# Four key and value units moved out of layer 1's attention, with its mask added by TensorE

## The chip, the cores and the metric

The kernel runs on all eight cores of one Trainium2 chip, the same program on each, with a sixteenth part of the batch per element: every core holds two batch elements (tokens 128, width 256) from the first layer to the last and writes its own output. Its time is that of the slowest core, in device microseconds. Each core has TensorE (PE, matrix products), VectorE (DVE), ScalarE (ACT), GpSimd (POOL) and SyncE (SP), which issues the transfers; the engines run their own instruction lists and wait for each other by semaphores.

## The reference, cut to what matters

Four layers in a row, each a cross-attention to the same context; two of them carry an MLP. Shapes: x and context are 16 x 128 x 256, in float32.

```python
x = L0(x, ctx)            # attention over the 128 rows, 16 heads, softmax, output product, residual
x = L1(x, ctx, mask)      # layer norm, 16 heads of 16 columns
                          # scores = q k / 4; scores = where(mask, scores, lowest float)
                          # softmax, values, output product, residual; layer norm, MLP 256-1024-256, residual
x = L2(x, ctx, ctx)       # twice: layer norm, 16 heads of 128 columns with one extra key and value, residual
                          # keys = ctx @ wk + bk,  values = ctx @ wv + bv   (256 x 2048 each)
                          # then layer norm, MLP, residual
x = L3(x, ctx, mask)      # 32 heads in 8 groups, residual, layer norm
```

The keys and values of L2's two attentions depend on the context alone. They are two times two products of 256 rows by 256 x 2048, and the kernel computes them ahead of L2, in pieces.

## The kernel before, in words

**Stages.** One program, in phases that meet at barriers of all engines: layer 0 (`layer0_phase`, to 105.9 us in the profiled core), layer 1's attention (`heads_phase`, named l1, 106.1 to 144.1), layer 1's MLP (`mlp_phase`, named m1, to 164.3), the two wide attentions of layer 2 (`wide_phase`, with a gap of a residual and a layer norm between them near 211 to 215), its MLP, and layer 3 (`grouped_heads_phase`). In a phase each engine has its own function, and its instructions stand in the order in which that function writes them, step by step (`STEPS`). A phase also opens the next one: the pieces called `opening` or `following` are instructions of the next phase, put into steps of this one. The waits of an instruction are on semaphores which other engines raise.

**Precision.** Most products split both sides into a high and a low part in float32r and add three products (`mm3`, L44; before it ScalarE rounds the high part, GpSimd or VectorE subtracts it for the low part). Some products take plain float32 (L929 is one). `keep_busy` (L52) issues filler products on TensorE that nobody reads.

**Key and value units.** `KeyValues` cuts layer 2's keys and values into 32 units: two layers, eight pairs of heads, keys (even unit) and values (odd unit). Two units, a pair's keys and values, are a chunk c. For a chunk SyncE loads 512 KB of raw weights (L195) and two rows of 256 numbers, each spread over 128 partitions (128 KB, L200): the value bias and the extra value. For a unit ScalarE rounds the weights (`act_hi`, L209), GpSimd subtracts (`pool_lo`, L220), TensorE does twelve products (`pe_sum`, through L44), and VectorE (L260, L267) or ScalarE (L250) adds a bias and sets the result (`dve_set`, `act_set`). For each chunk GpSimd also subtracts one row from the other into a buffer of its own, `vb` (L226), and VectorE adds that to the values (L260). SyncE's two row loads of chunk c wait for chunk c-2's subtraction.

```python
if c >= 2:
    sp.wait_ge(self.s_vb, c - 1)
for n in range(2):
    row = self.d["l2_vrows"][layer, n:n + 1, m * 2 * P:(m + 1) * 2 * P]
    sp.dma_start(self.rows[:, c % 2, n], row.to_broadcast([P, 2 * P]))...
```

24 units (`EARLY`) are made in layer 0; units 24 to 31 in layer 1, one in each of its first steps and two at its end (`kv_at`). Buffers of the raw weights, of the rows and of the split weights are reused in turn, so loads, splits and sums wait on each other.

**Layer 1's attention.** 16 heads in four units of 128 x 1024 scores. TensorE makes scores (L1310), VectorE scales them and adds the mask (L1251), VectorE takes the maximum of each row of a head (L1275), GpSimd subtracts it (L1179), TensorE turns the result (L1344, 128 x 128 transposes), ScalarE takes the exp (L1219), TensorE multiplies with the values (L1367). Units 2 and 3 use queries that are made in the steps themselves (L1053). VectorE makes the mask from bytes at the stage's start (L1246).

**Layer norms.** VectorE computes mean and variance, GpSimd takes the root in a few small instructions (L865, L885, L888), VectorE normalises (L896), TensorE turns (L902).

**The MLP and its neighbours.** In m1 SyncE loads layer 2's first query and output weights behind the MLP's own (L97, four loads of 512 KB); ScalarE splits the first of them (L2189) among the MLP's activations. The MLP's last products (L2071) are followed by three fillers, a wait for the residual, nine fillers, and then the layer norm's turns. The gap between the wide attentions has four and nine fillers in the same places.

## Time and profile before

| what | value |
|---|---|
| time, median of 3 runs | 346.79 us (338.17 to 353.82) |
| time of the profiled execution | 335.96 us |
| span of its slowest core | 334.4 us (cores 331.4 to 334.4) |
| TensorE busy | 290.7 us, 87% |
| VectorE, ScalarE, GpSimd busy | 53%, 54%, 51% |
| layer 1's attention, profiled core | 106.1 to 144.1 us |

The span is what the profiler saw of the program on one core; the time lies a little above it. Shares of busy time are means over stages with different limits: a stage is read by its own rows. In a timeline a row has the start in us, the busy time in us, engine, line, operation, output and inputs, shapes, the number of instructions in the row, and in brackets how long the engine sat idle just before and what ended that.

### The profile page before, as it was taken

To read this page: it belongs to the slowest core of one execution; us is meant where nothing else is said; L and a number is where in the kernel's file an instruction comes from. 1 tells how busy PE (TensorE), PEld (TensorE's weight loads), DVE (VectorE), ACT (ScalarE), POOL (GpSimd) and SP (SyncE) were. 2 spreads that over 40 slices of the span, in tenths; PEclk is the share of its full clock that TensorE was granted. 3 is DMA by queue.
4 is the path that set the end of the run, shared out by engine and by line. 5 is a ranking of instruction groups with operands and counts; after the bars stand their busy time and mean duration, and the time that the engine had idled before them with its cause. 6 is when DMAs were issued, how large, how long until landed. Compare 5 with 4: busy or idle time off the path is not lost. (4 is left out here: it accounts for less than half of the span.)

```text
span 334.4 us, 7908 instructions; the slowest of 8 cores (331.4 to 334.4 us)
## 1 busy us (share of the span) xinstructions
PE 290.7 (87%) x2390; PEld 258.3 (77%) x2390; DVE 175.7 (53%) x360; ACT 181.8 (54%) x428; POOL 171.0 (51%) x176
## 2 busy tenths in 40 slices
PE   4599998798979999899788999889998889899792
PEld 4487776576869988878688998779997779887561
DVE  1658768743454642523554554456454441489915
ACT  4545757664533656436267787158868266326330
POOL 3133347954622897710256776258756526047601
PEclk9959999999969999999999999999999999999997
DMA  4753535563550335332492432023231240000000
GB/s 104 190 171 96 104 124 151 106 183 95 138 147 18 94 86 154 125 48 86 133 139 95 126 124 66 2 63 129 65 126 19 112 143 0 2 0 2 3 0 31
DMA packets 14535, 30.12 MB, mean 90 GB/s; under 512 B 2720, under 2 KB 9248, under 8 KB 13984
## 3 DMA queue, kind: packets, MB, share of 16 engines
q1 hardware_dynamic: 14496, 29.63, 32.4%
q8 instruction: 21, 0.34, 0.5%
q14 instruction: 18, 0.15, 0.2%
HBM read 29.36 MB, written 0.26 MB: 89 GB/s over the span
## 5 line engine op out<-in xcount | busy, mean ns | idle before, releaser
L2359 ACT ACTIVATE l_probs<-l_psS,l_peak 128x129 f32<-128x129 f32 x64 | 23.1, 369 | 15.0 <-DVE l_peak L2398 14.9
L2324 POOL TENSOR_TENSOR l_probs<-l_probs,l_rden 128x256 f32<-128x256 f32 x32 | 19.6, 611 | 22.9 <-DVE l_rden L2418 22.4
L552 ACT ACTIVATE l_probs<-l_psT 128x1024 f32<-128x1024 f32 x16 | 16.4, 1022 | 15.7 <-PE l_psT L789 15.7
L2193 POOL TENSOR_TENSOR l_w_odd<-stage,l_w_odd 128x512 fp32r<-128x512 f32 x16 | 20.5, 1279 | 6.0 <-ACT l_w_odd L2189 5.8
L2398 DVE TENSOR_REDUCE l_peak<-l_psS 128x2 f32<-128x258 f32 x32 | 13.6, 426 | 17.6 <-PE l_psS L2483 17.4
L2497 PE MATMUL l_psA<-l_probsT,kv_v 128*128 128x128 f32 x128 | 20.0, 278 | 2.6 <-ACT l_probsT L2368 2.5
L220 POOL TENSOR_TENSOR kv_w_odd<-stage,kv_w_odd 128x512 fp32r<-128x512 f32 x11 | 14.1, 1286 | 14.5 <-ACT kv_w_odd L209 14.5
L2407 DVE TENSOR_SCALAR l_q_t<-l_psW,l_bq 128x256 f32<-128x256 f32 x32 | 15.5, 483 | 11.0 <-PE l_psW L44 9.9
L648 DVE TENSOR_REDUCE l_peak<-l_psS 128x4 f32<-128x1024 f32 x16 | 19.4, 1214 | 2.7 <-PE l_psS L775 2.7
L44 PE MATMUL l_psW<-hT,w_shared 128*128 128x256 f32 x132 | 20.6, 294 | 0.3 <-DVE hT L1587 0.3
L2413 DVE SCALAR_TENSOR_TENSOR l_attT<-l_psA,l_cols,l_attT 128x256 fp32r<-128x256 f32 x32 | 15.3, 478 | 10.1 <-ACT l_attT L2352 10.1
L1646 POOL TENSOR_TENSOR l_s_sb<-l_s_sb,l_peak 128x1024 f32<-128x1024 f32 (+1 forms) x8 | 14.3, 1790 | 11.1 <-DVE l_peak L1737 11.1
L2497 PEld LDWEIGHTS l_psA<-l_probsT,kv_v 128*128 128x128 f32 x128 | 16.9, 191 | 3.8 <-issue 3.8
L2483 PE MATMUL l_psS<-kv_k,l_q_t 128*128 128x129 f32 x128 | 19.7, 276 | 0.1
L220 POOL TENSOR_TENSOR hT<-stage,hT 128x512 fp32r<-128x512 f32 x8 | 10.3, 1285 | 15.2 <-ACT hT L209 15.2
L44 PEld LDWEIGHTS l_psW<-hT,w_shared 128*128 128x128 f32 x132 | 16.9, 189 | 0.9 <-issue 0.4
L2483 PEld LDWEIGHTS l_psS<-kv_k,l_q_t 128*128 128x128 f32 x128 | 16.9, 190 | 0.7 <-issue 0.7
L2193 POOL TENSOR_TENSOR w_shared<-stage,w_shared 128x512 fp32r<-128x512 f32 x12 | 15.4, 1281 | 2.6 <-ACT w_shared L2189 2.5
L2071 PE MATMUL m_psO<-stage,m_y 128*128 128x256 f32 x64 | 15.9, 379 | 0.0
L2352 ACT ACTIVATE l_attT<-l_psA,l_cols 128x256 fp32r<-128x256 f32 x32 | 15.1, 472 | 1.4 <-PE l_psA L2497 1.4
L44 PE MATMUL l_psW<-hT,l_w_odd 128*128 128x256 f32 x96 | 15.3, 295 | 0.5 <-POOL l_w_odd L2193 0.5
L44 PE MATMUL l_psO<-w_shared,l_attT 128*128 128x256 f32 x96 | 15.3, 295 | 0.0
(291 smaller groups left out, 818.6 us busy)
## 6 DMA issues: line engine op xcount, KB each, us to landing
stage<-in_l_kv SPq DMA_DIRECT2D x16, 512.0 KB, 4.4
stage<-in_l_qo SPq DMA_DIRECT2D x16, 512.0 KB, 5.1
kv_rows<-in_l_vrows SPq DMA_DIRECT2D x32, 128.0 KB, 4.4
stage<-in_m_w SPq DMA_DIRECT2D x4, 1024.0 KB, 5.4
stage<-in_l_w SPq DMA_DIRECT2D x2, 512.0 KB, 8.6
stage<-in_l_w SPq DMA_DIRECT2D x2, 256.0 KB, 5.6
l_rows<-in_l_rows SPq DMA_DIRECT2D x1, 384.0 KB, 4.5
kv_v<-in_l_w SPq DMA_DIRECT2D x1, 320.0 KB, 3.8
```

Of the source, the lines that this page charges most:

```text
L44: ins = pe.matmul(out, lhs(a), rhs(b), start=first and n == 0, stop=last and n == len(terms) - 1)
L220: pool.tensor_tensor(self.w(n, 1), self.raw(n), self.w(n, 0).bitcast(F32), ALU.subtract).then_inc(self.s_lo, 1)
L552: act.activation(probs[:, m:m + 2], psT[:, :, :].rearrange("p h (k q) -> p h k q", k=LB), ACT.Exp, scale=SCALE).then_inc(expd, 1)
L648: dve.tensor_reduce(peak[:, n % 2, 2 * half:2 * half + 2].rearrange("p h q -> p (h q)"), psS[:, :, :].rearrange("p h (q k) -> p (h q) k", ...
L2071: ins = pe.matmul(psO[:, b * D:(b + 1) * D], y[:, n, b * P:(b + 1) * P], w_raw[:, c:c + D], start=n == 0 and b == 0, stop=n == FT - 1 and ...
L2193: return eng.tensor_tensor(half_of(weight(j % 2, 1, part, 0, PART), half), raw_part(j, part, half), half_of(weight(j % 2, 0, part, 0, PART ...
L2324: pool.tensor_tensor(p, p, rden[:, h % 2].rearrange("p (b a) -> p b a", a=1) .to_broadcast([P, GROUP, P]), ALU.mult).then_inc(normed, 1)
L2359: ins = act.activation(probs[:, h % 2, b], psS[h % 2][:, b, 0:KEYS], ACT.Exp, bias=peak[:, h % 2, b:b + 1], accum_out=den[:, h % 2, b:b + 1])
L2407: dve.tensor_scalar(q_t[:, h % (LEAD + 1)], psum("q", h)[:, 0:TOK], SCALE, bq[:, layer, m:m + 1], ALU.mult, ALU.add)\
L2413: dve.scalar_tensor_tensor(attT[:, 1, c % QH], psA[c % 2][:, 0:TOK], col(c, C_EV), attT[:, 0, c % QH].bitcast(F32), ALU.add, ALU.subtract) ...
L2483: ins = pe.matmul(psS[h % 2][:, b, 0:KEYS], q_t[:, h % (LEAD + 1), b * P:(b + 1) * P], kv.k[:, h, b], start=True, stop=True)
L2497: ins = pe.matmul(psA[c % 2][:, b * P:(b + 1) * P], kv.v[:, c // H, b, c % H * P:(c % H + 1) * P], probsT[:, c % 2, b * P:(b + 1) * P], st ...
```

## The change

The units of layer 1 become fewer. A new number `LATE` = 28 parts the units: 0 to 23 stay in layer 0, 24 to 27 in layer 1 (at its steps 0 and 1, and two at its end), 28 and 29 go behind the last product of m1, and 30 and 31 into the gap between the wide attentions. In both places they replace filler products. The four late units are plain float32 products (`pe_sum_raw`): raw weights from a buffer of their own (`late_raw`) by a plain copy of the turned context (`cF`), with no rounding and no split. Layer 0 makes that copy in two new opening uses ("f"), two transposes on TensorE and one copy on ScalarE each, at steps 8 and 9.

The buffer `vb` is gone: GpSimd subtracts in place in the rows' own buffer (`pool_bias`), and SyncE's row loads of chunk c wait until the values of chunk c-2 are set. The raw weights and rows of chunks 14 and 15 are loaded in m1.

In layer 1, TensorE adds the mask: ahead of a unit's scores two products of 512 columns, a 128 x 128 constant `share` (1/128) by the mask, start the sum. VectorE takes the maximum straight from the scores, and VectorE subtracts; GpSimd's subtraction goes, and the scale goes into the exp.

```diff
+    LATE = 28
...
+        if n >= self.LATE:
+            return self.late_raw[:, n - self.LATE]
...
+        if 2 * c >= self.LATE:
+            to = self.late_raw[:, 2 * c - self.LATE:2 * c - self.LATE + 2].rearrange("p a n -> p (a n)")
+        else:
+            if c >= 2:
+                sp.wait_ge(self.s_lo, 2 * c - 2)
+            at = self.RAW_AT + c % 2 * 2 * self.UNIT
+            to = self.stage.raw[:, at:at + 2 * self.UNIT]
+        sp.dma_start(to, self.d["l2_kv"][c]).then_inc(self.s_in[c % 2], 16)
         if c >= 2:
-            sp.wait_ge(self.s_lo, 2 * c - 2)
-        at = self.RAW_AT + c % 2 * 2 * self.UNIT
-        sp.dma_start(self.stage.raw[:, at:at + 2 * self.UNIT], self.d["l2_kv"][c]).then_inc(self.s_in[c % 2], 16)
-        if c >= 2:
-            sp.wait_ge(self.s_vb, c - 1)
+            self.wait_set(sp, 2 * c - 3)
...
-            c = n // 2
-            pool.wait_ge(self.s_rows_in[c % 2], c // 2 * 32 + 32)
-            if c >= 2:
-                self.wait_set(pool, n - 4)
-            pool.tensor_tensor(self.vb[:, c % 2], self.rows[:, c % 2, 0], self.rows[:, c % 2, 1], ALU.subtract)\
-                .then_inc(self.s_vb, 1)
+            self.pool_bias(pool, n // 2)
+
+    def pool_bias(self, pool, c):
+
+        pool.wait_ge(self.s_rows_in[c % 2], c // 2 * 32 + 32)
+        pool.tensor_tensor(self.rows[:, c % 2, 0], self.rows[:, c % 2, 0], self.rows[:, c % 2, 1], ALU.subtract)\
+            .then_inc(self.s_vb, 1)
...
+    def pe_sum_raw(self, pe, n, ps):
+
+        pe.wait_ge(self.s_in[n // 2 % 2], n // 4 * 16 + 16)
+        cF, w = self.shared.cF, self.raw(n)
+        for i in range(2):
+            out = ps[:, i * 2 * P:(i + 1) * 2 * P]
+            for c in range(KT):
+                at = c * 2 * P
+                if n % 2:
+                    ins = pe.matmul(out, cF[:, i, c], w[:, at:at + 2 * P], start=c == 0, stop=c == KT - 1)
+                else:
+                    ins = pe.matmul(out, w[:, at + i * P:at + (i + 1) * P], cF[:, :, c], start=c == 0, stop=c == KT - 1)
+        ins.then_inc(self.s_sum, 1)
...
-                              self.vb[:, n // 2 % 2].rearrange("p (a n) -> p a n", a=1).to_broadcast([P, GROUP, 2 * P]),
+                              self.rows[:, n // 2 % 2, 0:1].to_broadcast([P, GROUP, 2 * P]),
...
-    opening = {-5: ("c", 0), -4: ("p0", 0), -3: ("p1", 0), -2: ("c", 1), -1: ("v", 0), 1: ("p2", 0), 3: ("p3", 0), 7: ("v", 1)}
+    opening = {-5: ("c", 0), -4: ("p0", 0), -3: ("p1", 0), -2: ("c", 1), -1: ("v", 0), 1: ("p2", 0), 3: ("p3", 0), 7: ("v", 1),
+               8: ("f", 0), 9: ("f", 1)}
...
+                elif name == "f":
+                    act.wait_ge(f_turned, k + 1)
+                    act.activation(kv.shared.cF[:, k], ps[:, 0:L].rearrange("p (c n) -> p c n", c=KT), ACT.Copy)\
+                        .then_inc(f_set, 1)
...
-                elif name == "c":
+                elif name in ("c", "f"):
                     pe.wait_ge(c_in[k % 2], 16 * (k // 2 + 1))
                     for j in range(KT):
                         ins = pe.transpose(ps[:, j * P:(j + 1) * P], c_raw[:, k % 2, j * P:(j + 1) * P], ident[:, :])
-                    ins.then_inc(c_turned, 1)
+                    ins.then_inc(c_turned if name == "c" else f_turned, 1)
...
-    kv_at = {n: [kv.EARLY + n] for n in range(kv.UNITS - kv.EARLY - 2)}
-    kv_at[END] = [kv.UNITS - 2, kv.UNITS - 1]
+    kv_at = {n: [kv.EARLY + n] for n in range(2)}
+    kv_at[END] = [kv.LATE - 2, kv.LATE - 1]
...
-            for c in range(kv.EARLY // 2 + 2, kv.UNITS // 2):
-                kv.sp_load(sp, c)
...
-                if s < UNITS:
-                    pool.wait_ge(peaked, s + 1)
-                    pool.tensor_tensor(s_sb[:, s], s_sb[:, s], peak[:, s].rearrange("p (n a) -> p n a", a=1)
-                                       .to_broadcast([P, UNIT, P]), ALU.subtract).then_inc(eased, 1)
...
+                    act.activation(probs[:, u].rearrange("p (a n) k -> p a (n k)", a=2), psT[:, :, :], ACT.Exp,
+                                   scale=SCALE).then_inc(expd, 1)
...
-            dve.tensor_scalar(mask[:, :], mask_raw[:, :].bitcast(U8), -1.0, F32_LOWEST, ALU.add, ALU.mult).then_inc(mask_set, 1)
-            dve.wait_ge(mask_set, 1)
+            dve.tensor_scalar(mask[:, :], mask_raw[:, :].bitcast(U8), -1.0, MASKED_OUT, ALU.add, ALU.mult).then_inc(mask_set, 1)
+            dve.tensor_scalar(share[:, :], ident[:, :], 0.0, 1.0 / P, ALU.mult, ALU.add).then_inc(share_set, 1)
             for s in STEPS:
                 if s < UNITS:
+                    rows_of = psS[s % 2][:, :, :].rearrange("p j (u k) -> p (j u) k", k=P)
                     dve.wait_ge(scored, s + 1)
-                    dve.scalar_tensor_tensor(s_sb[:, s].rearrange("p (i b) k -> p i (b k)", b=GROUP),
-                                             psS[s % 2][:, :, :].rearrange("p j (m n) -> p (j m) n", n=TOK), SCALE,
-                                             mask[:, :].rearrange("p (a n) -> p a n", a=1).to_broadcast([P, SLOTS, TOK]),
-                                             ALU.mult, ALU.add).then_inc(masked, 1)
+                    dve.tensor_reduce(peak[:, s], rows_of, AX.X, ALU.max).then_inc(peaked, 1)
+                    dve.wait_ge(peaked, s + 1)
+                    dve.tensor_tensor(s_sb[:, s], rows_of, peak[:, s].rearrange("p (n a) -> p n a", a=1)
+                                      .to_broadcast([P, UNIT, P]), ALU.subtract).then_inc(eased, 1)
...
-                    dve.wait_ge(masked, s + 1)
-                    dve.tensor_reduce(peak[:, s], s_sb[:, s], AX.X, ALU.max).then_inc(peaked, 1)
...
+                if s == 0:
+                    pe.wait_ge(mask_set, 1)
+                    pe.wait_ge(share_set, 1)
+                if s >= 2:
+                    pe.wait_ge(eased, s - 1)
+                for j in range(2):
+                    pe.matmul(psS[s % 2][:, j], share[:, :], mask[:, :].rearrange("p (a n) -> p a n", a=1)
+                              .to_broadcast([P, 2, TOK]), start=True, stop=False)
...
-                                                k_t[slot, e, 2 * pair + m, at], start=e == 0, stop=e == 1)
+                                                k_t[slot, e, 2 * pair + m, at], start=False,
+                                                stop=m == 1 and b == GROUP - 1 and e == 1)
...
+                kv.sp_load(sp, kv.LATE // 2)
                 sp.wait_ge(w_lo, KT)
                 sp.wait_ge(fc, RAW_FIRST)
                 stage.load(sp, ahead, 0)
+                kv.sp_load(sp, kv.LATE // 2 + 1)
                 sp.wait_ge(outp, 1)
                 stage.load(sp, ahead, 1)
...
+                kv.act_set(act, kv.LATE, psK[0])
                 following.act(act, "t0", psW[0])
...
+                kv.dve_set(dve, kv.LATE + 1, psK[1])
                 following.dve(dve, "t1", psW[1])
...
-                keep_busy(pe, psH[0], ident, 3)
+                for n in range(2):
+                    kv.pe_sum_raw(pe, kv.LATE + n, psK[n])
             else:
                 following.pe(pe, "values", None, psN[KT])
             pe.wait_ge(added, 1)
             if wide_next:
-                keep_busy(pe, psH[0], ident, 9)
...
-                    keep_busy(pe, psT, ident, 4)
+                    if r < LAYERS:
+                        pe.wait_ge(expd, r * H)
+                        for n in range(2):
+                            kv.pe_sum_raw(pe, HOLE_UNITS[n], late_bank(n))
+                    else:
+                        keep_busy(pe, psT, ident, 4)
                     pe.wait_ge(added, r)
-                    keep_busy(pe, psO, ident, 9)
+                    if r == LAYERS:
+                        keep_busy(pe, psO, ident, 9)
```

How instructions move on three engines. First GpSimd, from the layer norm at layer 0's end into layer 1's steps. Before (`L226` is the subtraction of a chunk's rows, `L888` the root, `L220` a split, `L1179` the subtraction of the maxima):

```order
L226 TENSOR_TENSOR kv_vb<-kv_rows 128x256 [waits kv_rows_in0,kv_set]
L865 MEMSET l_ln_power 128x2
L885 TENSOR_SCALAR l_ln_shifted<-l_ln_mean_var 128x2 [waits l1_ln_aggregated,l1_ln_power_set]
L888 TENSOR_TENSOR l_ln_rstd<-l_ln_shifted,l_ln_power 128x2 [waits l1_ln_shift]
L220 TENSOR_TENSOR l_xcs<-stage,l_xcs 128x512 [waits kv_hi] x2
L226 TENSOR_TENSOR kv_vb<-kv_rows 128x256 [waits kv_rows_in1,kv_set]
...
L220 TENSOR_TENSOR kv_w_odd<-stage,kv_w_odd 128x512 [waits kv_hi]
L220 TENSOR_TENSOR l_kv_w<-stage,l_kv_w 128x512 [waits kv_hi]
L226 TENSOR_TENSOR kv_vb<-kv_rows 128x256 [waits kv_rows_in0,kv_set]
L1179 TENSOR_TENSOR l_s_sb<-l_s_sb,l_peak 128x1024 [waits l1_peaked]
L1107 TENSOR_TENSOR w_shared<-stage,w_shared 128x512 [waits l1_w_hi]
```

Now:

```order
L234 TENSOR_TENSOR kv_rows<-kv_rows 128x256 [waits kv_rows_in0]
L894 MEMSET l_ln_power 128x2
L914 TENSOR_SCALAR l_ln_shifted<-l_ln_mean_var 128x2 [waits l1_ln_aggregated,l1_ln_power_set]
L917 TENSOR_TENSOR l_ln_rstd<-l_ln_shifted,l_ln_power 128x2 [waits l1_ln_shift]
L227 TENSOR_TENSOR l_xcs<-stage,l_xcs 128x512 [waits kv_hi] x2
L234 TENSOR_TENSOR kv_rows<-kv_rows 128x256 [waits kv_rows_in1]
...
L227 TENSOR_TENSOR kv_w_odd<-stage,kv_w_odd 128x512 [waits kv_hi]
L227 TENSOR_TENSOR l_kv_w<-stage,l_kv_w 128x512 [waits kv_hi]
L234 TENSOR_TENSOR kv_rows<-kv_rows 128x256 [waits kv_rows_in0]
L1136 TENSOR_TENSOR w_shared<-stage,w_shared 128x512 [waits l1_w_hi]
```

The rows' subtraction (now L234, in place in `kv_rows`) keeps its place ahead of the root and has lost its own wait for a set; the subtraction of the maxima is gone, and the split of `w_shared` now follows the rows directly.

SyncE, from the last chunk of layer 0 to the end of m1 (`L195` raw weights, now `L202`; `L200` rows, now `L207`; `L103` the MLP's weights; `L97` layer 2's weights). Before:

```order
L195 DMA stage<-in_l_kv 128x1024 [waits kv_lo]
L200 DMA kv_rows<-in_l_vrows 128x256 [waits kv_vb]
...
L195 DMA stage<-in_l_kv 128x1024 [waits kv_lo]
L200 DMA kv_rows<-in_l_vrows 128x256 [waits kv_vb]
...
L103 DMA stage<-in_m_w 128x2048 [waits l1_w_lo]
...
L103 DMA stage<-in_m_w 128x2048 [waits kv_lo]
...
L2201 DMA l_cols<-in_l_cols 128x36 x2
L97 DMA stage<-in_l_qo 128x1024 [waits m1_w_lo,m1_fc]
...
L97 DMA stage<-in_l_qo 128x1024 [waits m1_outp]
```

Now:

```order
L202 DMA stage<-in_l_kv 128x1024 [waits kv_lo]
L207 DMA kv_rows<-in_l_vrows 128x256 [waits kv_set]
...
L103 DMA stage<-in_m_w 128x2048 [waits l1_w_lo]
...
L103 DMA stage<-in_m_w 128x2048 [waits kv_lo]
...
L2240 DMA l_cols<-in_l_cols 128x36 x2
L202 DMA l_kv_raw<-in_l_kv 128x1024
L207 DMA kv_rows<-in_l_vrows 128x256 [waits kv_set]
...
L97 DMA stage<-in_l_qo 128x1024 [waits m1_w_lo,m1_fc]
...
L202 DMA l_kv_raw<-in_l_kv 128x1024
L207 DMA kv_rows<-in_l_vrows 128x256 [waits kv_set]
...
L97 DMA stage<-in_l_qo 128x1024 [waits m1_outp]
```

The row loads wait for `kv_set`, the values of the chunk two before, in place of `kv_vb`. Chunk 14 now stands ahead of m1's first load of layer 2's weights (L97) and chunk 15 behind it; both left layer 1.

TensorE, in layer 1 from the sum of unit 24 (the first `L44` into `l_psW`) to the last turns (`L1310` scores, now `L1339`; `L1344` turns, now `L1374`; `L1367` values, now `L1397`; `w_shared` by `cT` is the projection of values). Before:

```order
L44 MATMUL l_psW<-cT,kv_w_odd 128x256 [waits kv_lo]
...
L1310 MATMUL l_psS<-l_k_t,l_q_late 128x128 [waits l1_q_set,l1_k_lo,l1_masked]
...
L52 MATMUL l_psT<-ident 128x128 [waits l1_q_set]
...
L1344 MATMUL l_psT<-ident,l_s_sb 128x128 [waits l1_eased]
...
L44 MATMUL l_psO<-l_kv_w,cT 128x256 [waits kv_lo]
...
L1310 MATMUL l_psS<-l_k_t,l_q_late 128x128 [waits l1_q_set,l1_k_lo,l1_masked]
...
L44 MATMUL l_psW<-w_shared,cT 128x256 [waits l1_w_lo,kv_act_set]
...
L44 MATMUL l_psO<-cT,l_kv_w 128x256 [waits kv_set,kv_lo]
...
L1344 MATMUL l_psT<-ident,l_s_sb 128x128 [waits l1_expd,l1_eased]
...
L1367 MATMUL l_psO<-l_probs,l_v 32x128 [waits l1_expd,l1_v_set,kv_act_set]
...
L44 MATMUL l_psW<-kv_w_odd,cT 128x256 [waits kv_act_set,l1_v_set,kv_lo]
...
L1344 MATMUL l_psT<-ident,l_s_sb 128x128 [waits l1_expd,l1_eased]
```

Now (`L1329` are the mask's products):

```order
L44 MATMUL l_psW<-cT,kv_w_odd 128x256 [waits kv_lo]
...
L1329 MATMUL l_psS<-l_mask,l_share 128x512 [waits l1_eased]
...
L1339 MATMUL l_psS<-l_k_t,l_q_late 128x128 [waits l1_q_set,l1_k_lo]
...
L52 MATMUL l_psT<-ident 128x128 [waits l1_q_set]
...
L1374 MATMUL l_psT<-ident,l_s_sb 128x128 [waits l1_eased]
...
L44 MATMUL l_psO<-l_kv_w,cT 128x256 [waits kv_lo]
...
L1329 MATMUL l_psS<-l_mask,l_share 128x512 [waits l1_eased]
...
L1339 MATMUL l_psS<-l_k_t,l_q_late 128x128 [waits l1_q_set,l1_k_lo]
...
L44 MATMUL l_psW<-w_shared,cT 128x256 [waits l1_w_lo,kv_act_set]
...
L1374 MATMUL l_psT<-ident,l_s_sb 128x128 [waits l1_expd,l1_eased]
...
L1397 MATMUL l_psO<-l_probs,l_v 32x128 [waits l1_expd,l1_v_set,kv_set]
...
L1374 MATMUL l_psT<-ident,l_s_sb 128x128 [waits l1_expd,l1_eased]
```

The mask's products stand ahead of each unit's scores, and from the third unit on they wait for `l1_eased`, VectorE's subtraction two units before. Of four key and value sums up to the last turns two are left, those of units 24 and 25, in their old places.

## Rows read from the trace of the kernel before

**Rows 1.** The page's head: span, then busy time of each engine (share, instructions).
```profile
span 334.4 us, 7908 instructions; the slowest of 8 cores (331.4 to 334.4 us)
...
PE 290.7 (87%) x2390; PEld 258.3 (77%) x2390; DVE 175.7 (53%) x360; ACT 181.8 (54%) x428; POOL 171.0 (51%) x176
```
**Rows 2.** Layer 1's window: length, busy PE PEld DVE ACT POOL, clock, DMA share, GB/s.
```profile
106.10:144.10 38.00, 35.12 (x354) 32.32 (x354) 19.23 (x30) 20.29 (x33) 30.75 (x26) 1.00 0.37 105
```
**Rows 3.** Timeline, head of layer 1's attention: start, busy us, engine, line; idle in brackets.
```profile
106.24 0.99 DVE L1246 TENSOR_SCALAR l_mask<-l_mask_raw 128x256 f32<-128x256 uint8 x1 [0.69 <-PEq L388]
...
106.43 1.10 PE L1310 MATMUL l_psS<-l_k_t,l_q_early 32*128 32x128 f32 x16 [0.55 <-PEq L388]
...
109.33 0.48 DVE L1053 SCALAR_TENSOR_TENSOR l_q_late<-l_psT,l_cols,l_top 128x256 fp32r<-128x256 f32 x1 [0.45 <-ACT l_top L1048]
...
119.14 1.22 DVE L1251 SCALAR_TENSOR_TENSOR l_s_sb<-l_psS,l_mask 128x1024 f32<-128x1024 f32 x1
```
**Rows 4.** Timeline, end of layer 1's attention.
```profile
128.21 1.03 ACT L1219 ACTIVATE l_probs<-l_psT 128x1024 f32<-128x1024 f32 x1 [1.35 <-PE l_psT L1344]
128.46 1.66 PE L44 MATMUL l_psW<-cT,l_kv_w 128*128 128x256 f32 x12
...
130.05 1.08 PE L1367 MATMUL l_psS<-l_probs,l_v 128*32 128x128 f32 x32
...
131.26 0.60 ACT L1226 ACTIVATE l_o_sb<-l_psS 128x512 f32<-128x512 f32 x1 [0.20 <-PE l_psS L1367]
...
132.90 0.60 PE L1379 MATMUL l_psO<-ident,l_o_sb 128*128 128x128 f32 x4
```
**Rows 5.** Timeline, layer 0, the sum ahead of the first added turn.
```profile
44.53 1.67 PE L44 MATMUL l_psN<-cT,hT 128*128 128x256 f32 x12 [0.18 <-issue]
```
**Rows 6.** Timeline, tail of layer 0 (SPq is SyncE's queue of issues).
```profile
76.19 0.87 SPq L200 DMA_DIRECT2D kv_rows<-in_l_vrows  x2
...
86.97 0.69 DVE L260 TENSOR_TENSOR kv_v<-l_psS,kv_vb 128x512 f32<-128x512 f32 x1 [0.60 <-PE l_psS L44]
...
88.92 0.74 POOL L226 TENSOR_TENSOR kv_vb<-kv_rows 128x256 f32<-128x256 f32 x1
...
90.90 2.57 POOL L220 TENSOR_TENSOR l_xcs<-stage,l_xcs 128x512 fp32r<-128x512 f32 x2
91.04 2.58 DVE L896 TENSOR_SCALAR xn<-X,l_ln_mean_var,l_ln_rstd 128x256 f32<-128x256 f32 x2 [2.08 <-POOL l_ln_rstd L888]
...
104.87 0.68 DVE L260 TENSOR_TENSOR kv_v<-l_psS,kv_vb 128x512 f32<-128x512 f32 x1
```
**Rows 7.** Landings: rows (L200) issued at 95, at 121; layer 1's one row block.
```profile
DMA to landing us min/median/max: 3.3/3.7/4.2
...
DMA to landing us min/median/max: 4.8/6.0/7.2
...
l_rows<-in_l_rows SPq DMA_DIRECT2D x1, 128.0 KB, 2.8
```
**Rows 8.** Landings of the MLP's two 1 MB loads (L103), issued at 122.2 and 133.9.
```profile
DMA to landing us min/median/max: 9.2/9.2/9.2
...
DMA to landing us min/median/max: 6.0/6.0/6.0
```
**Rows 9.** Timeline, layer 1's MLP.
```profile
144.42 1.97 PE L929 MATMUL m_psH<-full,stage 128*128 128x256 f32 x8 [0.56 <-DVEq L992]
...
146.47 12.85 SPq L97 DMA_DIRECT2D stage<-in_l_qo  x4
...
152.19 0.63 ACT L2189 ACTIVATE w_shared<-stage 128x512 fp32r<-128x512 f32 x1 [2.64 <-DMA stage<-in_l_qo]
...
155.69 2.75 PE L2071 MATMUL m_psO<-stage,m_y 128*128 128x256 f32 x12
...
161.94 0.73 DVE L896 TENSOR_SCALAR xn<-X,l_ln_mean_var,l_ln_rstd 128x256 f32<-128x256 f32 x2 [1.46 <-POOL l_ln_rstd L888]
162.50 0.91 PE L902 MATMUL m_psW<-ident,xn 128*128 128x128 f32 x4 [0.86 <-DVE xn L896]
```

52 lines of the change are left out of this document (31 added, 21 removed).

## The prediction

> **What bounds the kernel now.** I read the page's head first [rows 1]: TensorE is busy 87% of a 334.4 us span, no other engine over 54%. That share is an average, so I took the stages apart. In the stage that the change empties, layer 1's attention, TensorE is busy 35.12 of 38.00 us [rows 2]: it is the bound there, and GpSimd, busy 30.75 of the 38.00, comes second. Then I read three places in the timeline. At the head and the end of layer 1's attention [rows 3, 4] the reader is to see TensorE's rows standing end to end, key and value sums (L44) between the scores, turns and values of the attention. At layer 0's tail [rows 6] TensorE waits: the layer norm's root (L888, on GpSimd) stands behind a row difference (L226), and the normalising (L896) sat idle 2.08 us for the root. In the MLP [rows 9] ScalarE waits 2.64 us for a weight load, and TensorE's last twelve matmuls stand behind what ScalarE does next. So there are three bounds: TensorE in layer 1, a chain over GpSimd at the end of layer 0, a transfer in the MLP. The change helps the first and touches the other two.
>
> **Layer 0, the two plain turns.** Two steps of layer 0 get two transposes each, some 0.4 us (four 128x128 records of this kind; L902 takes 0.91 for four with their waits [rows 9]). At step 8 TensorE's gap ahead of the sum at 44.53 is 0.18, so 0.22 is left over [rows 5]; at step 9 I count no gap, so 0.4 more. The copies fall into idle time of ScalarE. I take +0.7; 0 if a later wait absorbs it, 0.9 if the first gap does not help.
>
> **Layer 0, the row loads.** GpSimd now subtracts in place, so SyncE may load the rows of chunk c only when the values of chunk c-2 are set; before, they had been taken off into vb long ahead. For chunk 10 the load was issued at 76.19 [rows 6]. Now it waits for the set at 86.97, which ends at 87.66, and its two issues (0.87 together in the row at 76.19) go out at 87.7 and 88.1. The nearest row for the landing is the pair issued at 95.2 and 95.5: 3.3 and 4.2 us after their issues [rows 7]; so the second lands at 92.3, and the difference that began at 88.92 begins there: +3.4 us. Behind it on GpSimd stands the root, and for the root wait the normalising, the turns and all sums after them. Part comes back: the two normalising instructions took 2.58 us while GpSimd split weights (the row at 90.90), 0.73 in the MLP [rows 6, 9]. Those splits now start later still, since their raw load is queued on SyncE behind the waiting rows. I let one of the two run free, -1.0, and take +2.4. Bounds: 2.8 us to landing (one row block alone [rows 7]) and both free, 3.4-1.4-1.85 = +0.1; nothing free, +3.4.
>
> **The barrier.** SyncE's last rows now wait for the last set, 104.87 plus 0.68, and their two issues take 0.87: 106.4. All engines meet there, before at 105.9 at the latest, as layer 1's first instructions start at 106.24 and 106.43 behind it [rows 3, 6]: +0.5; 0.3 if TensorE and not the set came last there.
>
> **Layer 1.** Removed from the steps up to the last exp: two sums of 1.66 us on TensorE, GpSimd's four subtractions and half its splits. Added: per unit, two matmuls of 512 columns. Twelve of 256 columns take 1.66, so two of 512, a third of the columns, cost about 0.5 [rows 4]; four units, 2.0. Scores of unit 0 also wait for the mask and a new 128x128 constant on VectorE (0.99, and about 0.25 for half the columns from float), where they had begun at 106.43: 0.1 + 0.99 + 0.25 + 0.1 + 0.5 + 1.1 puts their end near 3.05 us after the stage's start rather than at 1.4. VectorE then does a reduction and a subtraction per unit, each like the scaling of 1.22 in size, and two pairs and two steps of queries (0.48) stand ahead of the scores of unit 2 [rows 3]: 3.05 + 4 x 1.22 + 2 x 0.48 and some 0.7 of steps between engines, 9.6. From there TensorE runs end to end by the durations above: turns of unit 0 end at 12.4 (1.08 for 32 short matmuls is the size of such a group [rows 4]), the sum at 13.9, scores of unit 3 at 15.4, fillers and turns at 17.2, the value projection at 18.6, turns at 19.65, values at 20.75, turns of unit 3 at 22.05. The last exp can begin there; before, it began at 128.21, 22.1 after the same start [rows 4]. So the gain up to the last exp is 0: what the two sums give, the masks and the later start take. Behind it two more sums (the first at 128.46) had filled waits only in part: the values at 130.05 began 0.81 after the exp's end, the turn at 132.90 began 1.04 after the copy's [rows 4]. I count 0.25 of each as the step from engine to engine, near the 0.20 that ScalarE sat idle ahead of its copy: -1.35. Bounds: both sums whole, -3.3; and +1.0, if the later start is not made up. The freed GpSimd and the two sums behind the residual change nothing on this path.
>
> **The MLP's loads.** SyncE now issues 512 KB of raw weights and two blocks of rows ahead of the two loads at 146.47, at the place where ScalarE already waits. The nearest row is the MLP's first load at 122.2, issued as close behind the same three transfers: 9.2 us to landing, 6.0 for the same size alone at 133.9 [rows 8]. That is +3.2 for 1 MB; the first half, for which ScalarE waits, comes out earlier, so I take +2.3. Bounds 0 (a core whose load was early has room) and +4.2 (the second raw load, issued behind, shares too). By the Trainium skill, DMA: Bandwidth & Descriptors, section Anatomy of one DMA, which speaks of GpSimd's path, a transfer costs about 2.0 us plus its bytes at 436 GB/s; as an estimate from that, the 0.77 MB ahead take 1.8 us, about 1.5 of it gone while the issues go out, so this term would be 0.3 and the sum 2.0 lower. The 9.2 us, behind the same three transfers, speaks against that.
>
> **The two gaps.** Plain sums are eight records each, as L929's, 1.97 us: two take 3.94. The MLP's gap from 158.44 (2.75 after 155.69) to 162.50 is 4.06, and the fillers stood there before [rows 9]. In the wide layers' gap the same residual, norm and fillers stand. Sets: ScalarE is idle, VectorE's 0.69 fits between the normalising and the affine. 0 us; if the cover were gone, up to 1.0 per gap.
>
> **Sum.** 0.7 + 2.4 + 0.5 - 1.35 + 2.3 = +4.55, with ends of -2.9 and +12 (both gaps uncovered). The profiled execution took 335.96 for its span of 334.4 [rows 1], so it gives 340.5. That execution is 2.2 under the lowest of the runs shown (338.17) and 10.8 under their median (346.79); on the lowest the sum gives 342.7. I take 342.
>
> **Rivals.** *Slower than can be missed*, chance 0.26: the row blocks, thin transfers, hold up what is queued behind. At layer 0's tail they land 7.2 us after issue, as one at 121.7 did [rows 7], at 95.3: +6.4 with nothing given back; in the MLP ScalarE's load takes the whole 9.2 where its split now starts 5.7 after the issue (146.47 to 152.19): +3.5. With the rest, 0.7 + 6.4 + 0.5 - 1.35 + 3.5 = +9.75: 345.7. It decides from the point where the two landings cost over 7 us together. For it: the 9.2 of [rows 8]; against: at 87.7 no raw load is just ahead. *Faster*, chance 0.12: my order of TensorE's work in layer 1 is wrong and VectorE alone paces it: the four reductions and subtractions, the two queries and the start give the last turns' data at 14.6, the exp ends at 16.8 instead of 23.1, with 1.35 behind -7.65; loads hidden: 328.3. Against: TensorE's 35.12 of 38 us. *Nothing new shows*, chance 0.04: waits and loads are hidden, only -1.35: 334.6. The forecast, 0.58.
>
> **How the numbers follow.** Two percent, about what a measurement of this kernel can tell from no change, is 6.8 us. Forecast and the last rival lie inside: same 0.62; slower 0.26; faster 0.12. The range: 334, near the low end of the sum on either level; 354, the median's level plus the sum and a part of the slower case, since runs of one kernel here spread over 15.7 us.
>
> **What will show it.** GpSimd's difference of chunk 10 waiting for rows, root 3 us later; layer 1's stage near 36.7 us; ScalarE's wait in the MLP near 5 us; gaps as long as now. Wrong if the rows land within 3 us, if the exp of unit 3 ends 3 us earlier in its stage, or if ScalarE's split in the MLP still starts 5.7 after the issue.

## The result, and the profile after

The changed kernel took 356.56 us in the median of 4 runs (355.06 to 366.06), the kernel before 342.48 beside it (337.88 to 353.82); the ratio is 1.053, 95% interval 1.044 to 1.063. The ratio compares only the runs of the faster of two states that a program on all cores shows, here 337.88 and 338.17 us before and 355.06 to 357.64 after. It is slower by about 18 us, where 342 and no difference were forecast, and it lies above the range of 334 to 354.

The head of the page after: the span, then busy time of each engine.

```profile
span 356.1 us, 7762 instructions; the slowest of 8 cores (345.6 to 356.1 us)
...
PE 299.8 (84%) x2336; PEld 264.2 (74%) x2336; DVE 173.4 (49%) x361; ACT 179.7 (50%) x426; POOL 158.6 (45%) x168
```

Against [rows 1] the span grew by 21.7 us, GpSimd has 12 us less to do, and TensorE has 9 us more busy time with 54 instructions fewer: more of its work ran at the lower clock (mean granted clock of these two cores 0.97 before, 0.94 after). No engine's load explains the loss, so it has to be waits. To find them I cut each core's span at five instructions that both kernels have: VectorE's normalising in layer 0, the making of the mask, and the normalisings of the MLP, of the first wide attention and of the second. The table has the mean over eight cores (lowest and highest).

| stretch, us | before | after | difference | forecast |
|---|---|---|---|---|
| start to layer 0's normalising | 90.8 (90.3-91.5) | 102.4 (99.6-104.7) | +11.6 | +3.1 |
| to layer 1's mask | 14.2 | 15.3 | +1.1 | +0.5 |
| to the MLP's normalising (layer 1) | 35.6 (35.5-35.7) | 36.2 (34.6-36.9) | +0.6 | -1.35 |
| to the wide attention's normalising (MLP) | 19.8 (19.6-20.5) | 25.2 (23.3-27.5) | +5.4 | +2.3 |
| to the second wide attention's | 51.4 | 50.9 | -0.5 | 0 |
| to the end | 120.7 | 120.8 | +0.1 | 0 |

Two places hold 17 of the 18 us. The timeline of the kernel after, tail of layer 0 (start, busy us, engine, line; in brackets the idle time before it and what ended that):

```profile
92.06 0.74 POOL L234 TENSOR_TENSOR kv_rows<-kv_rows 128x256 f32<-128x256 f32 x1 [3.65 <-DMA kv_rows<-in_l_vrows]
93.34 0.63 ACT L216 ACTIVATE hT<-stage 128x512 fp32r<-128x512 f32 x1 [3.05 <-DMA stage<-in_l_kv]
...
95.16 0.68 DVE L282 TENSOR_TENSOR kv_v<-l_psS,kv_rows 128x512 f32<-128x512 f32 x1
95.94 0.81 SPq L207 DMA_DIRECT2D kv_rows<-in_l_vrows  x2
96.85 1.62 SPq L202 DMA_DIRECT2D stage<-in_l_kv  x1
101.37 0.74 POOL L234 TENSOR_TENSOR kv_rows<-kv_rows 128x256 f32<-128x256 f32 x1 [4.76 <-DMA kv_rows<-in_l_vrows]
...
102.66 0.71 POOL L917 TENSOR_TENSOR l_ln_rstd<-l_ln_shifted,l_ln_power 128x2 f32<-128x2 f32 x1
...
103.48 2.67 DVE L925 TENSOR_SCALAR xn<-X,l_ln_mean_var,l_ln_rstd 128x256 f32<-128x256 f32 x2 [5.50 <-POOL l_ln_rstd L917]
```

The end of this chain is the forecast's: the set (95.16, done at 95.84), the rows behind it (95.94), GpSimd's difference waiting for them (101.37), root, normalising. It only happens 8 to 9 us later than it was drawn (the set was to end at 87.66, the difference to begin at 92.3), since the set itself is late. The row at 96.85 says why: the next raw weights are issued right behind the rows that waited, so their split, sum and set are late for the rows after. In the rows of before [rows 6] the set at 86.97 released nothing on SyncE.

The MLP of the kernel after: the landings of layer 2's first two loads (L97, issued at 160.6 and 161.0), and the timeline.

```profile
DMA to landing us min/median/max: 11.1/11.6/12.0
```

```profile
165.18 1.06 PE L44 MATMUL m_psH<-hT,m_w_fc 128*128 128x256 f32 x6
...
171.82 0.63 ACT L2228 ACTIVATE w_shared<-stage 128x512 fp32r<-128x512 f32 x1 [8.14 <-DMA stage<-in_l_qo]
...
172.95 1.62 PE L44 MATMUL m_psH<-hT,m_w_fc 128*128 128x256 f32 x6 [5.85 <-ACT m_y L2032]
...
177.14 2.75 PE L2108 MATMUL m_psO<-stage,m_y 128*128 128x256 f32 x12
...
179.73 1.89 PE L263 MATMUL m_psK<-cF,l_kv_raw 128*128 128x256 f32 x8
181.46 1.89 PE L261 MATMUL m_psK<-l_kv_raw,cF 128*128 128x256 f32 x8
183.94 0.88 PE L931 MATMUL m_psW<-ident,xn 128*128 128x128 f32 x4 [0.60 <-DVE xn L925]
```

This is the slowest core. ScalarE waits 8.14 us where it waited 2.64 [rows 9] (5.8 and 1.8 on the mean over cores), TensorE 5.85 us behind it, and the six products at 172.95 take 1.62 us where six of the same line took 0.95 to 1.06 ahead of the wait. The gap is as forecast: two plain sums of 1.89 us, and the turns at 183.94 begin 4.05 us after the last product's end (177.14 + 2.75), 4.06 before [rows 9].

### The profile page after: what moved, and what is told of

It reads as the page before. It is cut to its first block and busy times, and to the rows that moved or that the text cites. A ratio compares the mean times of both kernels' runs of the same rounds, so it can differ in the third digit from the quotient of the medians.

```text
span 356.1 us, 7762 instructions; the slowest of 8 cores (345.6 to 356.1 us)
## 1 busy us (share of the span) xinstructions
PE 299.8 (84%) x2336; PEld 264.2 (74%) x2336; DVE 173.4 (49%) x361; ACT 179.7 (50%) x426; POOL 158.6 (45%) x168
## 5 line engine op out<-in xcount | busy, mean ns | idle before, releaser
L2366 POOL TENSOR_TENSOR l_probs<-l_probs,l_rden 128x256 f32<-128x256 f32 x32 | 19.6, 614 | 24.2 <-DVE l_rden L2461 23.5
L234 POOL TENSOR_TENSOR kv_rows<-kv_rows 128x256 f32<-128x256 f32 x16 | 11.8, 740 | 36.3 <-DMA kv_rows<-in_l_vrows 36.3
L579 ACT ACTIVATE l_probs<-l_psT 128x1024 f32<-128x1024 f32 x16 | 16.4, 1024 | 16.2 <-PE l_psT L818 16.2
L2232 POOL TENSOR_TENSOR l_w_odd<-stage,l_w_odd 128x512 fp32r<-128x512 f32 x16 | 20.5, 1280 | 5.8 <-ACT l_w_odd L2228 5.8
L2543 PE MATMUL l_psA<-l_probsT,kv_v 128*128 128x128 f32 x128 | 19.9, 278 | 1.6 <-ACT l_probsT L2410 1.4
L44 PE MATMUL l_psW<-hT,w_shared 128*128 128x256 f32 x132 | 20.7, 295 | 0.4 <-DVE hT L1617 0.3
L2529 PE MATMUL l_psS<-kv_k,l_q_t 128*128 128x129 f32 x128 | 19.8, 276 | 0.2 <-issue 0.2
L227 POOL TENSOR_TENSOR kv_w_odd<-stage,kv_w_odd 128x512 fp32r<-128x512 f32 x10 | 12.8, 1280 | 15.3 <-ACT kv_w_odd L216 15.3
L1676 POOL TENSOR_TENSOR l_s_sb<-l_s_sb,l_peak 128x1024 f32<-128x1024 f32 (+1 forms) x8 | 14.3, 1792 | 11.1 <-DVE l_peak L1767 11.1
L2456 DVE SCALAR_TENSOR_TENSOR l_attT<-l_psA,l_cols,l_attT 128x256 fp32r<-128x256 f32 x32 | 15.3, 478 | 7.9 <-ACT l_attT L2394 7.9
L44 PE MATMUL m_psH<-hT,m_w_fc 128*128 128x256 f32 x72 | 14.0, 335 | 5.9 <-ACT m_y L2032 5.8
L44 PEld LDWEIGHTS l_psW<-hT,w_shared 128*128 128x128 f32 x132 | 16.9, 189 | 1.1 <-issue 0.7
L44 PEld LDWEIGHTS m_psH<-hT,m_w_fc 128*128 128x128 f32 x72 | 11.5, 214 | 7.4 <-issue 6.7
L2108 PE MATMUL m_psO<-stage,m_y 128*128 128x256 f32 x64 | 16.8, 395 | 0.0
L227 POOL TENSOR_TENSOR hT<-stage,hT 128x512 fp32r<-128x512 f32 x8 | 10.3, 1283 | 13.6 <-ACT hT L216 13.6
```

What stands on the lines that cost most here:

```text
L44: ins = pe.matmul(out, lhs(a), rhs(b), start=first and n == 0, stop=last and n == len(terms) - 1)
L227: pool.tensor_tensor(self.w(n, 1), self.raw(n), self.w(n, 0).bitcast(F32), ALU.subtract).then_inc(self.s_lo, 1)
L579: act.activation(probs[:, m:m + 2], psT[:, :, :].rearrange("p h (k q) -> p h k q", k=LB), ACT.Exp, scale=SCALE).then_inc(expd, 1)
L2108: ins = pe.matmul(psO[:, b * D:(b + 1) * D], y[:, n, b * P:(b + 1) * P], w_raw[:, c:c + D], start=n == 0 and b == 0, stop=n == FT - 1 and ...
L2232: return eng.tensor_tensor(half_of(weight(j % 2, 1, part, 0, PART), half), raw_part(j, part, half), half_of(weight(j % 2, 0, part, 0, PART ...
L2366: pool.tensor_tensor(p, p, rden[:, h % 2].rearrange("p (b a) -> p b a", a=1) .to_broadcast([P, GROUP, P]), ALU.mult).then_inc(normed, 1)
```

## The experiments

Each ran beside the kernel before, on the same chip. Ratio and interval are to it; the stretches are means over eight cores of one profiled execution. In the kernel with the new mask alone, where layer 0 is unchanged, layer 0 came to 91.9 us: executions differ by about 1 us there.

| kernel | ratio (95%) | layer 0 | layer 1 | MLP |
|---|---|---|---|---|
| before | 1 | 90.8 | 35.6 | 19.8 |
| after | 1.053 (1.044-1.063) | 102.4 | 36.2 | 25.2 |
| raw weights first | 1.040 (1.035-1.045) | 96.1 | 37.0 | 23.5 |
| after without turns | 1.057 (1.050-1.065) | 102.2 | 36.9 | 24.0 |
| raw weights first, no turns | 1.038 (1.030-1.045) | 96.2 | 36.5 | 24.5 |
| separate buffer | 1.029 (1.023-1.035) | 91.8 | 36.2 | 24.3 |
| chunk 14 behind | 1.056 (1.048-1.063) | 101.3 | 36.2 | 22.1 |
| buffer, chunk 14 behind | 1.027 (1.021-1.033) | 91.5 | 36.2 | 22.2 |
| the same, root first | 1.014 (1.004-1.024) | 92.0 | 36.8 | 20.6 |
| buffer, only rows moved | 1.007 (1.003-1.012) | 91.6 | 36.5 | 20.1 |
| all transfers placed | 1.005 (1.002-1.008) | 91.8 | 35.7 | 19.9 |
| the same, fillers | 0.999 (0.996-1.002) | 90.7 | 35.6 | 19.9 |
| all placed, old mask | 0.997 (0.994-1.000) | 92.2 | 33.1 | 20.3 |
| all placed, old mask, VectorE subtracts | 0.999 (0.996-1.002) | 92.1 | 34.2 | 20.2 |
| mask alone on before | 1.019 (1.013-1.026) | 91.9 | 39.7 | 19.8 |

### Layer 0: raw weights first

```diff
 for c in range(2, kv.EARLY // 2 + 2):
-    kv.sp_load(sp, c)            # raw weights of c, then rows of c
+    kv.sp_load(sp, c, False)     # raw weights of c
+    if c > 2:
+        kv.sp_rows(sp, c - 1)    # rows of c-1, same waits
+kv.sp_rows(sp, kv.EARLY // 2 + 1)
```

> The changed kernel with one order turned round in layer 0: SyncE issues the raw weights of chunk c ahead of the two row loads of chunk c-1, so that no raw load stands behind rows that wait for a set. All waits stay. Theory A, a ring: rows wait for the set of two chunks before, the next raw weights wait behind the rows on SyncE, and their split, sum and set then come late for the next rows; the delay grows from chunk to chunk. Then the normalising of layer 0, which starts at 102.4 us on the mean over cores now and at 90.8 before, returns to 92 to 95 (what is left are the rows' own landing and the plain turns), and the time falls by 7 to 10 us, to about 348. Theory B, the rows themselves: what costs is their late landing ahead of GpSimd's root, whatever the raw weights do. Then the normalising stays at 99 or later and the time above 353. Theory C, the added turns or a lower clock: no change, 356.

The normalising came to 96.1 us and the time to 350.09. That is theory A's direction, 6.3 us back by order alone, but 1 us beyond the end of its band. A ring over SyncE is more than half of the loss: rows wait for a set, raw weights stand behind the rows, and the next set waits for them. Up to chunk 7 the ring costs nothing: the raw loads go out within 0.3 us of before in the changed kernel. Then those of chunks 8 to 11 are 4.2, 7.4, 10.6 and 13.6 us late (means over cores), and with raw weights first 2.0, 2.2, 3.0 and 1.2: still late, but no longer more with every turn. The rest is in the next two experiments.

### Layer 0: the separate buffer

```diff
+self.vb = sb("vb", [P, 2, 2 * P])
-    self.wait_set(sp, 2 * c - 3)
+    sp.wait_ge(self.s_vb, c - 1)
...
+    self.wait_set(pool, 2 * c - 3)
-pool.tensor_tensor(self.rows[:, c % 2, 0], self.rows[:, c % 2, 0], ...
+pool.tensor_tensor(self.vb[:, c % 2], self.rows[:, c % 2, 0], ...
...
-               8: ("f", 0), 9: ("f", 1)}
+pool.tensor_tensor(kv.cF, cT high part, cT low part, ALU.add)   # in the MLP
```

> The changed kernel with the separate buffer for the row difference and the old waits of SyncE and GpSimd back; to make room, the plain context isn't copied in layer 0 (no added turns), but added up from its high and low parts by GpSimd in the MLP. Theories A and B: the whole loss of layer 0 goes, the normalising starts at 90.8 plus or minus 0.7, and the time falls by 11 to 12.5 us, to about 344.5. Theory C with the clock as cause: the loss stays wholly or in half, 350 or more. Had the GpSimd addition come late for the gap in the MLP, that stage (from normalising to normalising 25.2 us on the mean over cores, 19.8 before) would be over 26.

345.04 us, layer 0 at 91.8: theories A and B, and nothing of C. (This kernel leaves out the two turns as well; the next experiment shows that they cost nothing.) What GpSimd waited for shows the step between the two kernels. The view of the tile `kv_rows`, 20 to 110 us, of the kernel after, of raw weights first and of this one: what ended the idle time ahead of the tile's instructions (us, times), and the time from issue to landing.

```profile
  DMA kv_rows<-in_l_vrows: 12.9, 4
...
DMA to landing us min/median/max: 3.5/4.9/7.4
```

```profile
  DMA kv_rows<-in_l_vrows: 23.1, 6
...
DMA to landing us min/median/max: 3.8/4.7/7.7
```

```profile
  DVE kv_v L285: 0.9, 1
...
DMA to landing us min/median/max: 3.6/4.5/6.8
```

The rows land about as fast in all three; what differs is when they may start. With the separate buffer GpSimd never waits for rows. In the kernel after it does four times and with raw weights first six times. The separate buffer takes away the remaining 4 us with those waits; that they act through GpSimd's list, in which the next units' splits stand behind the difference, is read from the trace and no run parts it. The raw weights that stand right behind rows land late as well: those of chunks 8 to 11 took 5.8 to 7.1 us in the kernel after, 3.9 to 4.8 before (means over cores).

### Layer 0: the plain turns

```diff
-               8: ("f", 0), 9: ("f", 1)}
+               }        # the context is added up in the MLP, as above
```

> The changed kernel without the two plain turns in layer 0: the plain context is added up in the MLP, everything else as in the change, the in-place rows with their waits too. The forecast priced the turns at 0.7 us. If that holds, the normalising of layer 0 starts at 101.7 us on the mean instead of 102.4, within the spread of 2 us between executions. If the turns set the ring's pace (they delay the sums that the rows wait for), it falls by 3 or more, to 99 or less.

> The kernel with the raw weights issued ahead of the older rows, and without the two plain turns. Raw weights first left the normalising at 96.1 us on the mean; the unchanged layer 0 has it at 90.8 to 92 in the executions seen. If what remained is the rows' landing alone: 95 to 96.5. If the turns were half of it: 93.5 to 94.5. The forecast's own terms, 2.4 us for one late row and 0.7 for the turns, would give 93.5 to 94.5 here and 94 to 95 with the turns.

102.2 and 96.2 us, against 102.4 and 96.1 with the turns. The turns cost nothing that the profile can show, in either kernel; 0.7 had been forecast. The last kernel also sizes the forecast's own step, rows that land late ahead of the root with no raw weights held up behind them: 96.2 against 91.8 with the separate buffer, 4.4 us where 2.4 was forecast.

### The MLP: chunk 14 behind the loads

```diff
-kv.sp_load(sp, kv.LATE // 2)
 sp.wait_ge(w_lo, KT)
 sp.wait_ge(fc, RAW_FIRST)
 stage.load(sp, ahead, 0)
+kv.sp_load(sp, kv.LATE // 2)
 kv.sp_load(sp, kv.LATE // 2 + 1)
```

> The changed kernel with the raw weights and rows of chunk 14 issued behind the first two loads of layer 2's weights in the MLP, in place of ahead of them; chunk 15 follows. Theory D, the queue: ScalarE's split waits for a load that lands behind 0.77 MB more. Then the MLP's stage falls from 25.2 us to 20 to 21 and the time by 4 to 5 us, to about 352. Rival E, the transfers share bandwidth in whatever order: the stage stays at 24 or more. Rival F: the units of chunk 14 now land late for the gap: the wait moves into the gap, which grows from 4.2 us to 6 or more, and the stage stays above 22.

> Both of these together: the separate buffer and the old waits, the plain context added up in the MLP, and chunk 14 behind layer 2's first loads. If the two losses add up (A and D): 356.6 - 12 - 5 = 339.5, against 338 to 342 before no difference, within 1%. If the two shared a cause (a lower clock that follows from one late stage), the gain is smaller than the sum: 344 or more. If moving the units and the mask is worth what layer 1 was forecast to give, it is below before by 1 us; layer 1's stage shows 34 to 35 us from the mask to the next normalising against 35.6 before.

Neither kernel did what theory D had: the time stayed at 356.54, and with the separate buffer at 346.33, where 339.5 was expected if D were all. The stage fell to 19.6 us on some cores (19.8 in the second kernel) and grew to 27.5 (28.1) on others. The timeline of the second of the two kernels, on its slowest core, at the MLP's end:

```profile
159.84 0.72 POOL L236 TENSOR_TENSOR kv_vb<-kv_rows 128x256 f32<-128x256 f32 x1 [14.28 <-DMA kv_rows<-in_l_vrows]
166.02 0.72 POOL L236 TENSOR_TENSOR kv_vb<-kv_rows 128x256 f32<-128x256 f32 x1 [5.46 <-DMA kv_rows<-in_l_vrows]
167.37 0.71 POOL L920 TENSOR_TENSOR l_ln_rstd<-l_ln_shifted,l_ln_power 128x2 f32<-128x2 f32 x1
168.19 0.73 DVE L928 TENSOR_SCALAR xn<-X,l_ln_mean_var,l_ln_rstd 128x256 f32<-128x256 f32 x2 [9.97 <-POOL l_ln_rstd L920]
...
168.75 1.20 PE L934 MATMUL m_psW<-ident,xn 128*128 128x128 f32 x4 [9.11 <-DVE xn L928]
```

On this core ScalarE's long wait is gone (1.24 us), and another took its place: GpSimd has the differences of chunks 14 and 15 ahead of the root, the rows of chunk 15 land 16.4 us after their issue, and normalising and turns wait for the root. Rival F had the sign, a longer gap and a stage above 22 us, but not this cause.

### The MLP: root first

```diff
-for c in range(kv.LATE // 2, kv.UNITS // 2):
-    kv.pool_bias(pool, c)
 clear_semaphores(nc, pool)
 following.pool(pool, "root")
+for c in range(kv.LATE // 2, kv.UNITS // 2):
+    kv.pool_bias(pool, c)
```

> The kernel with the separate buffer, the plain context added up in the MLP and chunk 14 behind layer 2's first loads, with one more order turned round: in the MLP GpSimd takes the layer norm's root ahead of the row differences of chunks 14 and 15. In the kernel without this, the core that came last waited 9.1 us at the MLP's end for the normalising, behind the difference of chunk 15, whose rows landed 16.4 us after their issue. Theory G: that queue on GpSimd is what is left of the MLP's loss. Then the wait ahead of the layer norm's turns falls under 1.5 us on every core, though VectorE's set of unit 29 may still wait for rows behind it; the stage comes to 20 to 21.5 us on the mean over cores (22.2 without, 19.8 before). Rival H: the late rows hold VectorE's set and through it the affine just as long: the stage stays above 22.

Theory G: the stage came to 20.6 us and the wait ahead of the turns to 0.92 us on every core. The time, of two runs, came to 1.014 of before against 1.027; these intervals overlap, so the stage decides and not the time. The slowest core still has a stage of 23.7 us, by a wait of 4.55 us for ScalarE's load. Its timeline:

```profile
169.09 0.71 POOL L920 TENSOR_TENSOR l_ln_rstd<-l_ln_shifted,l_ln_power 128x2 f32<-128x2 f32 x1
169.76 1.45 POOL L236 TENSOR_TENSOR kv_vb<-kv_rows 128x256 f32<-128x256 f32 x2
...
170.78 0.30 PE L934 MATMUL m_psW<-ident,xn 128*128 128x128 f32 x1 [0.92 <-DVE xn L928]
```

### The MLP: raw weights or rows

```diff
-kv.sp_load(sp, kv.LATE // 2)              # raw weights and rows
+kv.sp_load(sp, kv.LATE // 2, False)       # raw weights, same place
...
 stage.load(sp, ahead, 1)                  # at the end of layer 1
+for c in range(kv.LATE // 2, kv.UNITS // 2):
+    kv.sp_rows(sp, c)
```

> The separate buffer, the context added up in the MLP, and of the two chunks in the MLP only the row blocks moved away (to the end of layer 1); the raw weights stay where the change put them: chunk 14 ahead of layer 2's first loads, chunk 15 behind. With the rows in place ScalarE's load landed 7.4 to 9.0 us after its issue and the MLP's stage was 24.4 us (kernel with the separate buffer). If the thin rows are what holds the queue: the landing falls to 5.5 to 6.5 us and the stage to 20 to 21.5. If the 512 KB of raw weights are: the landing stays at 7 or more and the stage above 23. Half each: 22 to 22.5.

The stage fell from 24.3 to 20.1 us with all raw weights where the change put them: the thin rows are what holds this queue. ScalarE's load lands 5.5 us after its issue, 8.0 with the rows there (means over cores). ScalarE's first split, with the rows there and with the rows away (each on its slowest core):

```profile
156.33 0.63 ACT L2235 ACTIVATE w_shared<-stage 128x512 fp32r<-128x512 f32 x1 [5.71 <-DMA stage<-in_l_qo]
```

```profile
153.30 0.63 ACT L2243 ACTIVATE w_shared<-stage 128x512 fp32r<-128x512 f32 x1 [2.40 <-DMA stage<-in_l_qo]
```

The two row blocks are 256 KB of the 768 KB that stood ahead. By the Trainium skill, DMA: Bandwidth & Descriptors, section Anatomy of one DMA, which speaks of GpSimd's path, they would be 0.6 us, an estimate from their bytes at 436 GB/s. The measurement differs and decides: taking them and chunk 15's away gave 2.5 us of ScalarE's wait and 4.2 us of the stage. GpSimd's root has no part in that, since in both kernels the wait ahead of the turns is 0.6 us on every core. The rest fits TensorE's clock. With the rows there it was at 1.2 GHz for a part of this stage on all eight cores (clock of the stage 0.87 to 0.93), behind TensorE's own wait for ScalarE; with the rows away on none. Two cores with nearly the same wait of ScalarE show what that costs, the stage of the kernel after where it waited 4.13 us and of this kernel where it waited 3.97 (view by windows: length, busy PE PEld DVE ACT POOL, clock, DMA share, GB/s):

```profile
151.00:174.27 23.27, 20.55 (x105) 17.30 (x104) 7.31 (x17) 9.05 (x18) 4.05 (x7) 0.93 0.70 126
```

```profile
143.14:164.64 21.50, 18.93 (x106) 16.00 (x104) 7.31 (x17) 9.06 (x18) 5.32 (x8) 1.00 0.44 124
```

### All transfers placed

```diff
-kv.sp_load(sp, kv.LATE // 2)
...
 stage.load(sp, ahead, 0)
-kv.sp_load(sp, kv.LATE // 2 + 1)
+kv.sp_load(sp, kv.LATE // 2, False)
 sp.wait_ge(outp, 1)
 stage.load(sp, ahead, 1)
+kv.sp_load(sp, kv.LATE // 2 + 1, False)   # rows at the end of layer 1
```

> The separate buffer and the old waits; the plain context added up in the MLP; the rows of chunks 14 and 15 loaded at the end of layer 1; the raw weights of chunk 14 behind layer 2's first two loads, those of chunk 15 behind its second two. Theory A, D and G together (every loss is a queue: rows that wait on SyncE, loads ahead of the ones that ScalarE waits for, differences ahead of the root on GpSimd): the MLP's stage is 19.5 to 20.5 us on all cores, layer 0 to the normalising 90.5 to 92, and the time within 1% of before, 0.99 to 1.01. What then remains is layer 1's stage, 36.2 against 35.6 on the mean: at full clock 34.5, with lower clock 36.9. Rival: something else of the change (the units in the gaps, the clock) costs: 1.02 or more.

338.44 us, 1.005 of before: with the three queues put right, 16 of the 18 us are back, and what remains is small. Layer 1's stage is 34.5 to 34.7 us on four cores and 36.7 to 36.9 on the others. The view by windows, first of a short core and then of a long one (length, busy PE PEld DVE ACT POOL, clock, DMA share, GB/s):

```profile
103.60:111.60 8.00, 6.58 (x63) 5.75 (x64) 5.28 (x7) 3.71 (x7) 4.85 (x6) 1.00 0.06 18
...
127.60:138.30 10.70, 8.85 (x95) 8.09 (x87) 3.94 (x11) 5.56 (x8) 5.65 (x5) 1.00 0.07 15
```

```profile
103.80:111.80 8.00, 6.64 (x51) 5.51 (x52) 3.96 (x5) 3.27 (x6) 4.68 (x6) 0.79 0.09 18
...
127.80:140.60 12.80, 10.63 (x96) 9.82 (x96) 4.58 (x13) 6.35 (x9) 5.63 (x5) 0.87 0.08 24
```

At the head and the end of the stage the long cores have part of their time at the lower clock, 1.2 GHz; the kernel after has the same two figures, 0.79 and 0.87, on its slowest core. The head's follows TensorE's wait for the mask and the constant (1.63 us here), the end's the waits of 1.2 and 1.0 us where two sums had stood. The head costs 1.5 us, as the last exp begins 22.1 to 22.2 us behind the making of the mask on the short cores and 23.7 on the long ones.

### Fillers in the wait for the mask

```diff
 if s == 0:
+    keep_busy(pe, psO, ident, 10)
     pe.wait_ge(mask_set, 1)
```

> The kernel with the new mask and all transfers placed, plus ten filler products on TensorE at the head of layer 1's steps, ahead of its wait for the mask and the constant (in the changed kernel it sat idle 2.33 us there, and the records behind it ran long). Theory K: the spread of layer 1's stage over cores, 34.5 to 36.8 us, is the clock that falls in this wait. Then the stage is 34.4 to 35.0 on all cores and the mean 1 us shorter than 35.7. Rival: the clock falls in the later waits too (for the exp, 1.14 us, and the copy, 0.97 us), or for another reason: the spread stays.

The stage was 35.5 to 36.1 us on all cores. The head ran at full clock on every core, as theory K has it, and the spread went; one core kept the lower clock at the end, 36.1 us. But the fillers hold up unit 0's scores, which begin 2.8 us behind the making of the mask, 1.9 without them, so the mean is 35.6 us, 35.7 without: not the 1 us shorter that the theory had. The time goes by the slowest core and came to 0.999 of before, against 1.005; these intervals only just overlap, and a gain of half a percent is not shown. Fewer fillers were not tried.

### The mask's two halves

```diff
-# TensorE: share x mask ahead of scores; VectorE: maximum, subtract
+# VectorE: scale and add the mask, maximum; GpSimd: subtract    (old mask)
```

> The kernel just before with the old mask: VectorE scales and adds the mask, GpSimd subtracts the maxima, no mask products. What is left of the change is the four units alone. Theory I: the mask by TensorE gives nothing, as its start waits for VectorE and the clock falls in that wait; then layer 1's stage is shorter here, 34.5 us or less on the mean, and the time 1 to 2 us below the kernel with the new mask. Theory J: the mask helps, since GpSimd's subtractions of 1.89 us go: layer 1's stage is longer here, above 36.5.

```diff
 # old mask, then on VectorE behind the maximum, GpSimd's gone:
+dve.wait_ge(peaked, s + 1)
+dve.tensor_tensor(s_sb[:, s], s_sb[:, s], peak..., ALU.subtract).then_inc(eased, 1)
```

> All transfers placed, four units moved, the old mask (VectorE scales and adds it), but the maxima are subtracted by VectorE behind its reduction, as in the change; GpSimd subtracts nothing. With the old mask and GpSimd's subtraction layer 1's stage was 33.1 us on the mean; with TensorE's mask and VectorE's subtraction 35.7. If the loss of 2.6 lies in TensorE's mask products and the start that waits for the mask: the stage is 33 to 33.8 here, or shorter, since TensorE's wait of 1.78 us for GpSimd's last subtractions goes (VectorE's 1.23 against GpSimd's 1.9). If it lies in the subtractions that stand on VectorE ahead of the last queries: 34.5 or more. The time: 0.99 to 1.00 of before in the first case, 1.005 in the second.

> The kernel before with the new mask and the subtraction by VectorE, and nothing else; the units stay in layer 1. By the forecast's sum (masks of 0.5 us four times, start later by 1.65 us, TensorE without room) layer 1's stage grows by 2 to 3 us from 35.6. If GpSimd was the pace, it shrinks by 1 or more. If VectorE's late start only lowers the clock, it grows by 1 on some cores alone.

Theory I: with the old mask layer 1 is 33.1 us, 2.5 shorter than before. That kernel took 335.66 us, 0.997 of before with an interval that ends at 1.000: 5% faster than the kernel after, and at the edge of a difference to the one before. With VectorE's subtraction added it is 34.2, with the mask products as well 35.7. These means mix the two levels of the clock. On the cores whose stage ran at full clock throughout, the three are 33.0 (seven cores), 33.3 (two) and 34.5 to 34.7 us (four): of 2.6 us, 0.3 are the subtractions on VectorE, 1.3 the products and their start, and 1.0 is the lower clock, which one core had with the old mask, six with VectorE's subtraction and four with the products. So the first case of the expectation for VectorE's subtraction holds, 33 to 33.8 us, and the time of 0.999 fits it too. On the kernel before, the mask alone costs 4.1 us, above what its expectation had: 3.4 on the four cores at full clock, 4.9 on the four others, where the clock fell behind the wait for the mask. TensorE's waits show both halves: the first row is of the kernel with the mask alone, the other two of the one with VectorE's subtraction.

```profile
106.22 0.70 PE L1302 MATMUL l_psS<-l_mask,l_share 128*128 128x512 f32 x2 [1.63 <-DVE l_share L1245]
```

```profile
116.89 1.11 PE L1347 MATMUL l_psS<-l_k_t,l_q_late 32*128 32x128 f32 x16 [1.46 <-DVE l_q_late L1091]
...
128.49 1.06 PE L1381 MATMUL l_psT<-ident,l_s_sb 128*128 128x128 f32 x8 [1.06 <-DVE l_s_sb L1311]
```

The queries of the second pair wait behind VectorE's subtraction, and TensorE, which had its own work there before, waits for them. At full clock this is nearly made up: with the old mask TensorE waits 1.78 us for GpSimd's last subtractions, here 1.06 for VectorE's, and the last exp begins 20.7 us behind the making of the mask, 20.6 with the old one.

## Why the prediction was wrong

- **The row loads in layer 0: the step that failed.** Forecast +2.4 with an end at +3.4; measured +10 to +11.6, of which the order of raw weights and rows is 6.3. The mechanism (rows behind a set, the difference ahead of the root) stands in the trace, and by itself it measures 4.4. The working took one chunk and left its set where it was in the trace of before. It even said that the splits start later because their raw load is queued behind waiting rows, and booked that as a gain. With a wait on a product of the loop itself the delay runs round: rows, raw weights behind them, split, sum, set, rows. In the profiled core the raw loads of chunks 10 and 11 stand 10.2 us apart (86.70 and 96.85), 6.9 before (75.47 and 82.34); the delay begins at chunk 8 and grows by some 3 us with each. The timeline of SyncE's queue, first after (it goes on with the rows at 95.94 and 96.85 above), then before:

```profile
85.80 0.80 SPq L207 DMA_DIRECT2D kv_rows<-in_l_vrows  x2
86.70 0.38 SPq L202 DMA_DIRECT2D stage<-in_l_kv  x1
```

```profile
75.47 0.33 SPq L195 DMA_DIRECT2D stage<-in_l_kv  x1
...
82.34 0.33 SPq L195 DMA_DIRECT2D stage<-in_l_kv  x1
```

- **The slower rival** had the right place and the right direction, 0.26, but a single landing of 7.2 us as its price, 345.7 in all. Thin rows do hold what is queued behind: in the MLP, and in layer 0 the raw weights, by some 2 us. The rows themselves land about as fast in layer 0 as before.
- **The MLP's loads: mis-sized.** +2.3 forecast, +5.4 measured. The nearest row, 9.2 us, was right: ScalarE's load landed 8.8 us after its issue on the mean (7.1 to 11.1), 4.8 before, and ScalarE's wait grew by 4.0 us. The step from 3.2 down to 2.3 was not, and a term was missing: behind the wait TensorE's clock fell, which cost some 1.6 us where two cores can be set side by side (23.3 us with a wait of 4.13, 21.5 with one of 3.97). **The gap at no cost** missed a part: the sums fit, but the change also put two row differences ahead of the root on GpSimd, and the forecast counted ScalarE and VectorE there and not GpSimd. In the kernel after they are covered on every core, as ScalarE waits longer; with ScalarE's load put right they cost up to 8.3 us of the stage (28.1 against 19.8).
- **The bytes.** The estimate by the rule of the Trainium skill, DMA: Bandwidth & Descriptors, section Anatomy of one DMA, a sum 2.0 lower, was set aside for the row of 9.2 us. Rightly, as the landing of 8.8 us shows; for the raw weights alone it is not contradicted, since with them ahead the stage is 20.1 us, 19.8 before.
- **Layer 1.** Forecast 34.25 us; measured 34.5 to 34.7 at full clock (four cores of the kernel with all transfers placed) and 36.2 on the mean in the kernel after. The chain was right, start of the first scores included (unit 0's scores end 3.1 us into the stage, and on the one core of the kernel after at full clock the last exp begins 22.2 us behind the making of the mask, 22.0 before; what follows it took 12.4 us, 13.6 before, so the sums gave 1.2 and not 1.35). So the rival in which VectorE alone paces the stage did not come. What the sum did not price is the clock, which on the other seven cores fell behind the wait for the mask, and on three of them again at the stage's end.
- **The plain turns** cost 0, not 0.7; **the barrier** +1.1, not +0.5; **the wide gap** 0, as forecast.

## What to carry to other kernels

When an edit frees a buffer by letting a load wait for a later event, ask whether that event depends on the loads queued behind the waiting one: then the cost is a longer period of the loop, not one landing, and it grows with every turn once the loads' lead is used up (here from chunk 8 on). Look in every in-order list (SyncE's issues, GpSimd's small jobs ahead of a root) for what stands behind the new wait, and put first what does not wait. Thin row loads belong where nobody is behind them: moved to the end of the stage before, they gave back 4.2 us, while 512 KB of weights left ahead of the awaited load cost 0.3 us at most (20.1 against 19.8). And where an edit makes TensorE wait, price its clock behind the wait as well as the wait.

## What the runs showed of the hardware

- A row of 1 KB spread over 128 partitions (128 KB) is dear among other loads: in the MLP of the kernel after, the second such row landed 10.0 us after its issue, 4.0 after the first (166.07 and 170.08 us), while 512 KB of weights ahead of them had landed in 4.3.
- An issue itself took longer with more transfers under way: 2.2 and 2.3 us for the rows of chunk 15 in the MLP, with five of SyncE's loads not yet landed, 0.33 and 0.44 for those at 95.94, with none. The number alone does not set it: the weights at 96.85, behind those two, took 1.62.
- Waits that come new to a busy TensorE can cost more than their length. Behind a wait of 1.6 us for the mask, four cores of the kernel with the mask alone ran at 1.2 GHz for a while and took 40.4 to 40.5 us for the stage; the four others, with the same wait, kept full clock and took 38.9 to 39.0. What decides between them no run here shows. Where only sums were taken away, with the old mask, seven cores of eight kept full clock through waits of up to 1.8 us, and the eighth lost 0.7 us.
